# Three places instead of four for the rounded parts of A, and one more closing chunk split ahead

## The edit

`a_hi` has three places. Their release is told by a new semaphore `a_hi_used`, which TensorE raises after the last product with the high part of a ring chunk, ahead of the products with its low part; as VectorE reads the high part too, ScalarE also waits for that chunk's low part. The space of `a_hi` that is freed, and some more, becomes a tensor `apart` of four tiles, which holds the first closing chunk of row 8, high part and low part; the chunk is loaded and split ahead and is no longer native. `HI` also sets how many chunks after a sum's last one VectorE takes the sum out of PSUM: three instead of four.

```diff
--- before.py
+++ after.py
@@ -16,7 +16,7 @@
 HALF = 2
 CHUNKS = TILES // HALF
 RAW = 9
-HI = 4
+HI = 3
 GROUP = 2
 FIRST = 6
 BANKS = 4
@@ -36,7 +36,7 @@
 
 Ahead = namedtuple("Ahead", "row where column freed_by")
 AHEAD = [Ahead(0, "h", 0, 1), Ahead(1, "h", 2, 3), Ahead(5, "x_hi", 0, 3), Ahead(3, "x_lo", 0, 3),
-         Ahead(9, "x_hi", 4, 7), Ahead(7, "x_lo", 4, 7), Ahead(13, "x_hi", 8, 11), Ahead(11, "x_lo", 8, 11)]
+         Ahead(8, "apart", 0, 5), Ahead(9, "x_hi", 4, 7), Ahead(7, "x_lo", 4, 7), Ahead(13, "x_hi", 8, 11), Ahead(11, "x_lo", 8, 11)]
 
 KEPT = {(0, 0): ("h", 4), (0, 1): ("h", 6), (1, 0): ("h", 8), (1, 1): ("h", 10)}
 BEHIND = 13
@@ -203,6 +203,9 @@
         a_lo = sb("a_lo", [P, RAW, HALF, BLOCK], F32R)
         a_raw = nc.alloc_sbuf_tensor_at("a_raw", [P, RAW, HALF, BLOCK], F32, offset=base_of_raw)
         a_hi = sb("a_hi", [P, HI, HALF, BLOCK], F32R)
+        base_of_apart = base_of_raw + (RAW + HI) * HALF * BLOCK * mybir.dt.size(F32)
+        apart = sb("apart", [P, 2 * HALF, BLOCK], F32R)
+        apart_place = nc.alloc_sbuf_tensor_at("apart_place", [P, 2 * HALF, BLOCK], F32, offset=base_of_apart)
 
 
         side = sb("side", [P, blocks, BLOCK])
@@ -231,6 +234,7 @@
         home_in = {home: sem("home_in_%s%d" % home) for home in
                    [(a.where, a.column) for a in AHEAD] + list(KEPT.values())}
         a_hi_made, a_lo_made, a_used = sem("a_hi_made"), sem("a_lo_made"), sem("a_used")
+        a_hi_used = sem("a_hi_used")
         x_hi_made, x_lo_made = sem("x_hi_made"), sem("x_lo_made")
         b1_seeded, s_made, h_summed = sem("b1_seeded"), sem("s_made"), sem("h_summed")
         h_raw_made, h_hi_made, h_lo_made = sem("h_raw_made"), sem("h_hi_made"), sem("h_lo_made")
@@ -254,17 +258,17 @@
             where, c = home
             if where == "h":
                 return h_lo_place[:, c:c + HALF, :]
-            return (x_hi_place if where == "x_hi" else x_lo_place)[:, c + HALF:c + 2 * HALF, :]
+            return {"x_hi": x_hi_place, "x_lo": x_lo_place, "apart": apart_place}[where][:, c + HALF:c + 2 * HALF, :]
 
         def hi_at_home(home):
             where, c = home
-            return {"h": h_hi, "x_hi": x_hi, "x_lo": x_lo}[where][:, c:c + HALF, :]
+            return {"h": h_hi, "x_hi": x_hi, "x_lo": x_lo, "apart": apart}[where][:, c:c + HALF, :]
 
         def lo_at_home(home):
             where, c = home
             if where == "h":
                 return h_lo[:, c:c + HALF, :]
-            return (x_hi if where == "x_hi" else x_lo)[:, c + HALF:c + 2 * HALF, :]
+            return {"x_hi": x_hi, "x_lo": x_lo, "apart": apart}[where][:, c + HALF:c + 2 * HALF, :]
 
         def x_again(w):
             return x_lo_place[:, LATE + w % PLACES, :]
@@ -390,7 +394,9 @@
             def round_chunk(n):
                 act.wait_ge(landed(n), landings(n))
                 if not chunks[n].home and plan.ring[n] >= HI:
-                    act.wait_ge(a_used, plan.ring_users[plan.ring[n] - HI] + 1)
+
+                    act.wait_ge(a_hi_used, plan.ring[n] - HI + 1)
+                    act.wait_ge(a_lo_made, plan.made[plan.ring_users[plan.ring[n] - HI]])
                 nc.scalar.copy(hi(n), raw(n)).then_inc(a_hi_made, 1)
 
             def round_ahead(a):
@@ -666,8 +672,10 @@
                         begins = t == 0 and n == plan.first[s]
                         nc.tensor.matmul(total(s), lo_of[:, c.kb, k], hi(n)[:, t, :],
                                          start=begins, stop=False)
-                        nc.tensor.matmul(total(s), hi_of[:, c.kb, k], hi(n)[:, t, :],
-                                         start=False, stop=False)
+                        last = nc.tensor.matmul(total(s), hi_of[:, c.kb, k], hi(n)[:, t, :],
+                                                start=False, stop=False)
+                if n in plan.ring:
+                    last.then_inc(a_hi_used, 1)
                 if n in plan.made:
                     pe.wait_ge(a_lo_made, plan.made[n])
                 for t, k in tiles:
```

## The program it belongs to

```python
# x: 8192 x 128, adj: 8192 x 8192, W1, W2: 128 x 128, all fp32
def gnn(x, A, W1, b1, W2, b2):
    h = relu(A @ (x @ W1) + b1)
    return relu(A @ (h @ W2) + b2)
out = layernorm(x + gnn(x, adj, W1, b1, W2, b2), axis=-1)   # eps 1e-5
```

## The kernel as it stood

| | |
|---|---|
| time, median of 3 runs | 1440.98 us (1440.75 to 1441.2) |
| time of the profiled execution | 1441.26 us |
| its span | 1439.5 us |
| TensorE busy | 1431.0 us (99%), 6398 matmuls |
| VectorE busy | 1083.4 us (75%) |
| ScalarE busy | 911.3 us (63%) |
| granted TensorE clock | 0.999 |
| DMA | 443.90 MB, mean 308 GB/s |

### Its profile

The page is one execution under the profiler, slowest core; times in us unless marked ns, Lnnn a source line. Parts: engine busy times, 40 slices in busy tenths (PEclk is TensorE's granted clock), DMA queues, the critical chain, the costliest instruction groups (busy, mean ns, idle before and its releaser), DMA issues.

```text
span 1439.5 us, 16838 instructions
## 1 busy us (share of the span) xinstructions
PE 1431.0 (99%) x6398; PEld 1181.2 (82%) x6398; DVE 1083.4 (75%) x1050; ACT 911.3 (63%) x950; POOL 0.2 (0%) x4
## 2 busy tenths in 40 slices
PE   9999999999999999999999999999999999999998
PEld 7888888888888888888888888888888888888786
DVE  7999999977877766767667667667667567677897
ACT  6888888766666655656556555556555455565686
POOL 0000000000000000000000000000000000000000
PEclk9999999999999999999999999999999999999999
DMA  9999999999999888888888888878887788888895
GB/s 384 408 408 407 404 406 399 331 332 329 318 325 331 319 274 291 293 283 287 268 277 281 276 267 279 271 259 279 268 260 265 248 258 287 313 278 327 305 354 185
DMA packets 125793, 443.90 MB, mean 308 GB/s; under 512 B 13968, under 2 KB 14736, under 8 KB 125712
## 3 DMA queue, kind: packets, MB, share of 16 engines
q1 hardware_dynamic: 125424, 442.42, 87.3%
q10 hardware_dynamic: 288, 0.39, 0.1%
HBM read 438.57 MB, written 4.19 MB: 308 GB/s over the span
## 4 chain that ended last, share of the span: by engine, by line
PE 98%; DMA 1%; DVE 0%; ACT 0%; issue 0%; SPq 0%
PE one L676 14%; PE one L667 14%; PE one L669 14%; PE again L676 12%; PE again L667 12%; PE again L669 12%; PE two L667 6%; PE two L676 6%; PE two L669 6%; DMA a_raw<-a_t 1%; PE small L685 1%; PE one L700 1%; PE again L653 1%; ACT a_hi L394 0%; DVE side L541 0%; DVE stats L551 0%
## 5 line engine op out<-in xcount | busy, mean ns | idle before, releaser
L494 DVE TENSOR_TENSOR a_lo<-a_raw,a_hi 128x1024 fp32r<-128x1024 f32 x800 | 972.5, 1224 | 334.7 <-ACT a_hi L394 292.6
L394 ACT CAST a_hi<-a_raw 128x1024 fp32r<-128x1024 f32 x800 | 842.0, 1053 | 511.7 <-PE two L676 330.7
L667 PE MATMUL one<-a_hi,x_lo 128*128 128x512 f32 x886 | 346.1, 391 | 0.4 <-ACT a_hi L394 0.4
L669 PE MATMUL one<-a_hi,x_hi 128*128 128x512 f32 x886 | 344.8, 389 | 0.0
L676 PE MATMUL one<-a_lo,x_hi 128*128 128x512 f32 x886 | 305.6, 390 | 0.1
L667 PE MATMUL again<-a_hi,h_lo 128*128 128x512 f32 x586 | 232.2, 396 | 0.0
L669 PE MATMUL again<-a_hi,h_hi 128*128 128x512 f32 x586 | 228.2, 389 | 0.0
L676 PEld LDWEIGHTS one<-a_lo,x_hi 128*128 128x128 f32 x886 | 166.0, 188 | 36.0 <-DVE a_lo L494 1.7
L667 PEld LDWEIGHTS one<-a_hi,x_lo 128*128 128x128 f32 x886 | 166.2, 188 | 35.7 <-DVE x_lo L504 1.2
L669 PEld LDWEIGHTS one<-a_hi,x_hi 128*128 128x128 f32 x886 | 166.4, 188 | 34.1
L676 PE MATMUL again<-a_lo,h_hi 128*128 128x512 f32 x586 | 180.5, 389 | 0.0
(11 more groups left out here) (80 smaller groups left out, 472.9 us busy)
## 6 DMA issues: line engine op xcount, KB each, us to landing
a_raw<-a_t SPq DMA_DIRECT2D x808, 512.0 KB, 5.2
x_lo_place<-x_n SPq DMA_DIRECT2D x16, 256.0 KB, 5.6
side<-x_n SPq DMA_DIRECT2D x15, 256.0 KB, 7.0
out<-x_hi_place SPq DMA_DIRECT2D x15, 256.0 KB, 5.5
h_lo_place<-a_t SPq DMA_DIRECT2D x6, 512.0 KB, 8.1
x_hi_place<-a_t SPq DMA_DIRECT2D x3, 512.0 KB, 6.4
x_lo_place<-a_t SPq DMA_DIRECT2D x3, 512.0 KB, 7.1
side<-x_n ACTq DMA_DIRECT2D x1, 256.0 KB, 4.3
```

The lines of the kernel that those rows point to most:

```text
L394: nc.scalar.copy(hi(n), raw(n)).then_inc(a_hi_made, 1)
L494: nc.vector.tensor_tensor(lo(n), raw(n), hi(n), ALU.subtract).then_inc(a_lo_made, 1)
L667: nc.tensor.matmul(total(s), lo_of[:, c.kb, k], hi(n)[:, t, :], start=begins, stop=False)
L669: nc.tensor.matmul(total(s), hi_of[:, c.kb, k], hi(n)[:, t, :], start=False, stop=False)
```

## Expected

TensorE was taken to set the time, busy 1431.0 of 1439.5 us. 1440.98 us less 0.35 saved at row 8's first chunk plus 0.3 allowed for lost slack gave about 1440.9 us, range 1440.2 to 1442.5.

## On the chip

Run time went up by 0.84%.

The kernel after takes 1453.12 us (median of 4 runs, 1452.85 to 1453.49) against 1441.08 us before in the same comparison: slower, by a ratio of 1.0084 with a 95% interval of 1.0072 to 1.0096, about 12.0 us. The profiled execution took 1453.05 us with a span of 1451.3 us, against 1439.5 us.

What follows compares the result with a forecast made beforehand.

Steps and rivals of the forecast that it cites:

- row 8's first chunk: Closing: split instead of native, it holds TensorE 1.36 us instead of about 1.71, saving 0.35 us.
- a slack of 1.8 us instead of 2.7: Ring chunks: time to spare for rounding and subtraction before TensorE needs the low part, with three places instead of four.
- allowed 0.3 us: Closing: total cost allowed for slack running out at some rows, VectorE being busy 53.91 of 60 us.
- 2.2 us of statistics, inverse and residual: Closing: VectorE's other work between the subtractions of 1354.98 and 1358.36, given as why slack is tighter there.
- The loss of lead: Ring: rounding may start 3.2 us ahead of its use instead of 4.1, leaving 1.8 us slack instead of 2.7.
- In fused and DMA-fed stretches that costs nothing: Fused and DMA-fed stretches: the smaller slack of 1.8 us was claimed to add no time.
- the strongest way to the slower side: Closing: lead runs out in each of 8 row pairs, 0.5 us each, 4 us in all, 1444.6 us; slower had chance 0.08.

## Review

### Why the prediction was wrong

**The outcome and its main cause.** The kernel became 12.0 us slower (1453.12 against 1441.08 us), where 1440.9 us and no change had been forecast, in a range that ended at 1442.5 us. Between the two traces TensorE falls back by 2.9 us in five steps of 0.58 us and by 2.0 us in nine steps of 0.22 us, each of them at the small product that needs VectorE's copy of a finished sum, by 0.6 us at the end of the main part, and by 6.1 us net in the closing (6.3 us at the output products and 0.1 us right behind the step before, less 0.3 us at row 8's first chunk). That makes 11.6 of the 11.8 us by which the span is longer. The main cause, as the traces have it: with three places for the rounded parts instead of four, ScalarE and through it VectorE work with less lead ahead of TensorE, and VectorE's side work, which stands behind subtractions in its program, then finishes after TensorE needs it. Before, the copy of a finished sum ended 0.91 to 0.92 us ahead of the small product in each of the first 15 rows; after, 0.15 us ahead in every one of them, which is to say that the product starts as soon as the copy is there. No run took this cause away, so it is an explanation from the two traces alone.

**The step that failed: only the chunk's own parts were held to be on TensorE's path.** The prediction reckoned that with a ring of three places rounding and subtraction of a chunk keep a slack of 1.8 us instead of 2.7, and took that for the slack of everything. The two helpers that feed TensorE from VectorE have less. In a row that ended early in the main part of the kernel before (timeline: start us, us, engine, line, operation), the copy comes behind one subtraction, is done at 256.68, and TensorE wants it at 257.60:

```profile
254.86 1.23 DVE L494 TENSOR_TENSOR a_lo<-a_raw,a_hi 128x1024 fp32r<-128x1024 f32 x1 [0.43 <-ACT a_hi L394]
...
256.00 0.68 DVE L512 COPY s_sb<-one 128x512 f32<-128x512 f32 x1
...
256.24 0.39 PE L667 MATMUL one<-a_hi,x_lo 128*128 128x512 f32 x1
...
257.60 1.05 PE L685 MATMUL small<-w_sb,s_sb 128*128 128x128 f32 x8
...
258.41 0.48 PE L667 MATMUL one<-a_hi,x_lo 128*128 128x512 f32 x1
```

The same row in the kernel after:

```profile
253.49 0.40 PE L675 MATMUL one<-a_hi,x_hi 128*128 128x512 f32 x1
...
253.97 1.05 ACT L400 CAST a_hi<-a_raw 128x1024 fp32r<-128x1024 f32 x1 [1.47 <-issue]
...
255.06 1.23 DVE L500 TENSOR_TENSOR a_lo<-a_raw,a_hi 128x1024 fp32r<-128x1024 f32 x1 [1.10 <-ACT a_hi L400]
...
256.20 0.68 DVE L522 SCALAR_TENSOR_TENSOR h_lo<-small,h_hi 128x512 fp32r<-128x512 f32 x1
...
256.80 1.22 DVE L500 TENSOR_TENSOR a_lo<-a_raw,a_hi 128x1024 fp32r<-128x1024 f32 x1
...
256.93 0.39 PE L673 MATMUL one<-a_hi,x_lo 128*128 128x512 f32 x1
...
257.93 0.68 DVE L518 COPY s_sb<-one 128x512 f32<-128x512 f32 x1
...
258.76 1.13 PE L693 MATMUL small<-w_sb,s_sb 128*128 128x128 f32 x8 [0.32 <-DVE s_sb L518]
259.65 0.48 PE L673 MATMUL one<-a_hi,x_lo 128*128 128x512 f32 x1
```

TensorE starts the last chunk ahead of the small product 0.69 us later (256.93 for 256.24), but VectorE starts its copy 1.93 us later (257.93 for 256.00). So the copy stands 1.24 us later against TensorE, more than the 0.92 us between its end and the small product before. From the copy's end (258.61) to the product (258.76) 0.15 us pass, so that of the 0.92 us only 0.77 were to spare, and the product starts 0.47 us late; the line shows 0.32 us of it as idle, the rest lies in the record of the matmul ahead. From the start of that chunk to the next chunk TensorE needs 2.72 us instead of 2.17, 0.55 us more, as the late start and the slower restart behind it both count. VectorE waits 1.10 us for the chunk whose rounding starts at 253.97, and from 255.06 it works without a pause: that subtraction, the rest of `h` (L522), the next subtraction, the copy. In later rows the excess is less, and the step is 0.22 us.

The Trainium skill (DVE: scalar operands, raw-bit mode, write accounting and state across instructions, section 5, Flops that outlive an instruction) says of VectorE that its queue is a single one worked off in order. The trace agrees: TensorE's sum was complete while VectorE was still in the subtraction of 256.80, and the copy began at 257.93, behind it.

**The closing had been allowed 0.3 us, and took 6.1 us net.** The prediction named the right stretch, and the right 2.2 us of statistics, inverse and residual between two subtractions, but asked only whether the next low part would be late. What is late is the total that comes behind the two following subtractions. VectorE before, rows 4 and 5 of the closing:

```profile
1357.17 0.48 PE L667 MATMUL again<-a_hi,h_lo 128*128 128x512 f32 x1
...
1359.99 1.23 DVE L494 TENSOR_TENSOR a_lo<-a_raw,a_hi 128x1024 fp32r<-128x1024 f32 x1 [0.41 <-ACT a_hi L394]
...
1361.13 0.68 DVE L533 TENSOR_TENSOR side<-again,side 128x512 f32<-128x512 f32 x1
...
1362.73 1.05 PE L700 MATMUL one<-w_sb,side 128*128 128x128 f32 x8
```

and after:

```profile
1363.63 0.47 PE L673 MATMUL again<-a_hi,h_lo 128*128 128x512 f32 x1
1363.65 1.23 DVE L500 TENSOR_TENSOR a_lo<-a_raw,a_hi 128x1024 fp32r<-128x1024 f32 x1 [0.98 <-ACT a_hi L400]
...
1364.40 0.40 PE L675 MATMUL again<-a_hi,h_hi 128*128 128x512 f32 x1
...
1364.88 1.05 ACT L400 CAST a_hi<-a_raw 128x1024 fp32r<-128x1024 f32 x1 [1.26 <-DVE a_lo L500]
...
1366.37 0.76 DVE L547 SCALAR_TENSOR_TENSOR side<-one,x_lo_place 128x256 f32<-128x256 f32 x2
...
1367.04 2.36 DVE L500 TENSOR_TENSOR a_lo<-a_raw,a_hi 128x1024 fp32r<-128x1024 f32 x2
...
1369.32 0.68 DVE L539 TENSOR_TENSOR side<-again,side 128x512 f32<-128x512 f32 x1
...
1370.05 1.16 PE L708 MATMUL one<-w_sb,side 128*128 128x128 f32 x8 [0.71 <-DVE side L539]
```

Before, the subtraction that leads this run of work began at 1354.98, 2.19 us ahead of TensorE's product at 1357.17. After, it begins at 1363.65, 0.02 us behind the same product at 1363.63, having waited 0.98 us for its rounded chunk. From there VectorE works without a pause to the total, done at 1370.00. Of the 2.21 us by which it starts later, 0.41 us is taken up by the pause that it had before at 1359.99, and 0.92 us by the time between the total's end at 1361.81 and TensorE's use at 1362.73. The remaining 0.88 us has to be a wait, and TensorE has 0.71 us of idle time there by the line. Fourteen weight loads of the output product now wait for the total, 9.3 us in all, with single waits up to 1.5 us; before there was one.

**The loss of lead was right in plain stretches and too small behind the small and output products.** The estimate was 2.7 - 1.8 = 0.9 us of lead lost per chunk, from the ring's depth and the earlier release. Away from the two products it is that. VectorE's subtraction of the last ring chunk of the main part begins 2.74 us ahead of TensorE's first product with this chunk before:

```profile
1317.92 1.23 DVE L494 TENSOR_TENSOR a_lo<-a_raw,a_hi 128x1024 fp32r<-128x1024 f32 x1 [0.44 <-ACT a_hi L394]
...
1320.66 0.39 PE L667 MATMUL again<-a_hi,h_lo 128*128 128x512 f32 x1
```

and 1.84 us ahead of it after:

```profile
1323.82 1.23 DVE L500 TENSOR_TENSOR a_lo<-a_raw,a_hi 128x1024 fp32r<-128x1024 f32 x1 [0.21 <-ACT a_hi L400]
...
1325.66 0.39 PE L673 MATMUL again<-a_hi,h_lo 128*128 128x512 f32 x1
```

At the copy the loss was 1.24 us and at the total 2.21 us. One reason is what the rounding now has to wait for. Before, the rounding of the chunk that TensorE begins at 256.24 was released by the last product ahead of the previous small product:

```profile
250.80 0.62 PE L676 MATMUL one<-a_lo,x_hi 128*128 128x512 f32 x2
...
251.25 1.05 PE L685 MATMUL small<-w_sb,s_sb 128*128 128x128 f32 x8
...
251.51 1.05 ACT L394 CAST a_hi<-a_raw 128x1024 fp32r<-128x1024 f32 x1 [0.30 <-PE one L676]
```

After, the rounding of the same chunk is the one of 253.97 above. It starts 0.08 us after the end of TensorE's high product of 253.49, which belongs to the chunk behind that small product, so the time of the small product and its delay go off the lead too. In the closing the rounding of 1364.88 starts 0.08 us after the end of the high product of 1364.40.

The profile puts this last wait, and 22.8 us of ScalarE's waits in 38 cases, down to VectorE:

```profile
ACT a_hi L400 <- DVE a_lo L500: 22.8, 38, 1.5
```

That is not what the code waited for. In each of the 38 cases the low part of the chunk three ring places back had been made more than 1.7 us before the rounding started, and in 37 of them TensorE's last high product with that chunk ended 0.08 us before it. So VectorE does not hold up ScalarE here; the circle goes from TensorE's late product to ScalarE's next rounding, from there to VectorE and back to TensorE. How much of the 12 us this circle makes, and how much the shorter ring alone would, stays open.

**"In fused and DMA-fed stretches that costs nothing" was wrong at row ends.** Inside these stretches it holds, for the delay doesn't grow between two rows' ends. But each end of a row has its small product behind VectorE's copy, and those came to 4.9 us. Where the main part ends a low part itself came late: from the subtraction of 1323.82 VectorE works without a pause through seven further pieces until the low part that TensorE needs is done at 1332.45, and TensorE waits. It had worked through the same pieces before, with 0.90 us more lead. This step cost 0.6 us.

**What was right.** TensorE sets the pace in both kernels, at 99% busy, and the 0.9 us of lead that a plain chunk loses were sized rightly. Row 8's first chunk, native before and now split ahead, takes 1.36 us of TensorE as reckoned, from 1388.28 to 1389.64 of the kernel after, against 1.71 us for a native chunk:

```profile
1388.28 0.39 PE L673 MATMUL again<-apart,h_lo 128*128 128x512 f32 x1
...
1389.64 0.39 PE L673 MATMUL again<-a_hi,h_lo 128*128 128x512 f32 x1
```

So about 0.35 us was saved there, and lost 35 times over elsewhere. Of the strongest way to the slower side, the mechanism (the lead runs out in the closing) is what the traces show; its size, 0.5 us in each of 8 pairs of rows and 4 us in all, was too small (6.3 us, 0.8 us per pair), and it left out the stretch ahead of the closing.

**What stays open.** That the helpers' place in VectorE's program is a sufficient cause, so that moving them earlier brings the time back with three places, wasn't tried. Two more parts of the change have no run of their own. One is row 8's first chunk, which takes TensorE 0.35 us less and leaves VectorE that much less time: it is rounded only at 1281.07 us, so it has no share in the 4.9 us lost by 1214.5 us, but how much of the closing's loss it makes was not parted. The other is that VectorE takes the sums of the second layer out of PSUM three chunks behind instead of four. The five steps of 0.58 us came before the first of these, at 305.7 us; ahead of each of the nine steps of 0.22 us VectorE still waited 0.21 us for a rounded chunk after it, so it does not account for them. The single step of 0.6 us at the end of the main part comes with a wait of 0.34 us for a low part (`h_lo`) and belongs to neither helper.

### What to carry to other kernels

Before a ring is made shorter, list everything that the bounding engine takes from the engines that feed it, not only the ring's own contents: a rare copy that stands in order behind a ring item inherits the ring's lead less that item's time, and at one place per row it is easily overlooked, as it waits for nothing before. Work out for each such item when it is done and when it is wanted (here 0.92 us apart in both places), and compare that with the lead that the shorter ring takes. Look also at which work of the bounding engine the new release stands behind: a rare product that comes in between takes its own time off the lead. And where the profile names a releaser, check in the code which element was waited for and when it was made. If a helper's place was fixed by counting chunks (`n - 4`), look at it again when the number of places changes.

### What the runs showed of the hardware that was not expected

In the first microseconds TensorE was slower in the profile of the kernel after, with the same instructions: the four records of the native chunk took 3.78 us instead of 1.99, and TensorE stood 1.54 us behind by the fourth product after them, with a granted clock shown as 1.00 in both windows. Whether the change has to do with it can't be told from one profile of each. It cost nothing in the end: by 34.6 us the delay was 0.0, in a stretch (20 to 100 us) where DMA is busy at a share of 1.03 and the kernel before has short gaps between chunks. The first line is of the kernel before, the second of the kernel after:

```profile
5.10 1.99 PE L653 MATMUL one<-a_raw,side 128*128 128x512 f32 x4 [0.69 <-DMA side<-x_n]
```

```profile
4.90 3.78 PE L659 MATMUL one<-a_raw,side 128*128 128x512 f32 x4 [0.50 <-DMA side<-x_n]
```
